# A graph-attention and mixture-of-experts kernel: a one-hot comparison changes its place and its operand, and the destination products wait for another engine step

**Trace summary.** One profiled execution on the slowest core, in us unless ns is written; L12 is line 12 of the kernel. 1 busy time (PEld: TensorE's weight loads), 2 busy tenths in 40 slices (PEclk: granted clock), 3 DMA queues, 4 the chain that ended last, 5 costly groups with the idle time before them and its releaser, 6 DMA issues.

```text
span 1459.5 us, 24809 instructions
## 1 busy us (share of the span) xinstructions
PE 1307.8 (90%) x7177; PEld 1097.5 (75%) x7177; DVE 1102.3 (76%) x3062; ACT 985.4 (68%) x2522; POOL 834.0 (57%) x886
## 2 busy tenths in 40 slices
PE   5933766799999999999999999999999999999998
PEld 3722444588888888888888888888888878887887
DVE  6735765688888888888888888888887878788543
ACT  3722655477776768676768686767686878787723
POOL 1337777766666666666666665666665656560000
PEclk9966688599999999999999999999999999999999
DMA  9564554444444444444444444444444343474000
GB/s 219 154 186 133 162 181 131 114 130 109 136 111 134 112 133 113 131 115 130 113 132 115 130 117 128 113 131 110 135 115 130 108 137 105 139 92 64 3 17 18
DMA packets 89789, 174.52 MB, mean 120 GB/s; under 512 B 22471, under 2 KB 56081, under 8 KB 89625
## 3 DMA queue, kind: packets, MB, share of 16 engines
q0 software_dynamic: 40448, 111.89, 30.1%
q1 hardware_dynamic: 48103, 60.78, 13.6%
q10 hardware_dynamic: 1106, 0.27, 0.1%
HBM read 159.26 MB, written 14.43 MB: 119 GB/s over the span
## 4 chain that ended last, share of the span: by engine, by line
PE 50%; DVE 21%; ACT 11%; issue 5%; POOL 4%; ACTq 2%; DMA 1%; DVEq 0%; POOLq 0%
PE agg_ps L1153 14%; PE ob L1226 14%; PE hb L1180 11%; DVE ring L861 5%; POOL ring L753 4%; ACT agg_ps L1387 3%; PE ob L1262 3%; ACT acc L1385 3%; DVE y L990 2%; DVE oh L796 2%; ACTq L662 2%; PE ob L1232 2%; ACT L1398 1%; ACT hT L1411 1%; PE kbank L1110 1%
## 5 line engine op out<-in xcount | busy, mean ns | idle before, releaser
L753 POOL DMA_INDIRECT ring<-table,srcE x832 | 802.0, 964 | 424.6 <-issue 212.9
L1153 PE MATMUL agg_ps<-ring,oh 128*128 128x260 f32 x1664 | 524.5, 413 | 17.3 <-ACT agg_ps L1387 16.1
L1385 ACT COPY acc<-agg_ps x831 | 307.2, 370 | 211.2 <-PE agg_ps L1153 134.4
L1226 PE MATMUL ob<-w_sb,hT 128*125 128x256 f32 x1600 | 409.4, 381 | 7.3 <-DVE y L990 7.0
L1153 PEld LDWEIGHTS agg_ps<-ring,oh 128*128 128x128 f32 x1664 | 299.2, 201 | 66.4 <-ACT agg_ps L1387 27.6
L1226 PEld LDWEIGHTS ob<-w_sb,hT 128*125 128x125 f32 x1600 | 295.7, 187 | 61.2 <-issue 17.3
L1387 ACT COPY agg_ps<-zc 128x260 f32 x832 | 314.7, 378 | 28.6 <-issue 2.3
L861 DVE TENSOR_TENSOR ring<-ring,kbank 128x1024 f32<-128x1024 f32 x208 | 244.7, 1214 | 40.9 <-ACT ring L1403 40.6
L1411 ACT ACTIVATE hT<-hb,b_sb 128x375 f32<-128x375 f32 (+1 forms) x272 | 153.9, 566 | 120.6 <-PE hb L1180 119.8
L990 DVE SCALAR_TENSOR_TENSOR y<-ob,cmb,y 125x256 f32<-125x256 f32 x400 | 188.5, 474 | 56.1 <-PE ob L1226 49.4
L1180 PE MATMUL hb<-xTh,w1l 128*128 128x376 f32 (+1 forms) x544 | 186.2, 423 | 0.0
(11 more groups left out here) (285 smaller groups left out, 1340.8 us busy)
## 6 DMA issues: line engine op xcount, KB each, us to landing
OT<-relb_d SPq DMA_DIRECT2D x52, 512.0 KB
ring<-table,srcE POOLq DMA_INDIRECT x832
y<-in_x_dram SPq DMA_DIRECT2D x50, 125.0 KB
out_dram<-y SPq DMA_DIRECT2D x50, 125.0 KB
table<-hrow SPq DMA_DIRECT2D x25, 227.5 KB
acc<-in_x_dram SPq DMA_DIRECT2D x2, 1568.0 KB
acc<-in_L_ffn_w_dram SPq DMA_DIRECT2D x1, 2048.0 KB, 12.3
w_sb<-in_L_ffn_w_dram SPq DMA_DIRECT2D x1, 2048.0 KB, 11.1
```

Source lines behind the costliest of these rows:

```text
L753: pool.indirect_dma_start(out=rings[b % RING][:, k, :], out_offset=None, in_=table[:, :], in_offset=bass.IndirectOffsetOnAxis(ap=srcE[:, t ...
L1153: T.matmul(bank_of[k // 8][k % 8], oh[:, (4 * b + q) % OHQ, k % 4, :], rings[b % RING][:, k, :], start=False, stop=True, skip_group_check= ...
L1226: t = T.matmul(o[0:Q, 0:D], hT[:, e % 2, f, cols], w2_sb[:, e, f, :], start=f == 0, stop=f == KC - 1)
L1385: A.copy(row_of[h][k % 8], closed[h][k % 8]).then_inc(S["ev"], 1)
```

**Timings so far.**

- time, median of 3: 1461.4 us (1460.66 to 1465.01)
- profiled execution, its own time: 1461.64 us, span 1459.5 us
- TensorE busy, whole span: 1307.8 us (90%)
- TensorE busy, 300 to 800 us: 486.73 us of 500
- VectorE busy, 300 to 800 us: 412.57 us of 500
- ScalarE busy, 300 to 800 us: 373.27 us of 500
- GpSimd busy, 300 to 800 us: 324.94 us of 500
- granted TensorE clock, 300 to 800 us: 1.00
- comparison, L796: 208 of 676 ns, 140.7 us

**Task.**

```python
src, dst = (edge_index[0], edge_index[1])
h = jnp.einsum('ni,hid->nhd', x, W)
e = jnp.einsum('ehd,hd->eh', h[src], a_src) + jnp.einsum('ehd,hd->eh', h[dst], a_dst)
e = jnp.where(e > 0, e, 0.2 * e)
e_max = jax.ops.segment_max(e, dst, num_segments=N)
alpha = jnp.exp(jnp.minimum(e - e_max[dst], 20.0))
alpha_sum = jax.ops.segment_sum(alpha, dst, num_segments=N)
msg = (alpha / (alpha_sum[dst] + 1e-08))[:, :, None] * h[src]
out_h = jax.ops.segment_sum(msg, dst, num_segments=N)
x = x + out_h.reshape(N, H * D) @ W_out
...
# for each expert e, on tokens = layernorm(x):
hid = jax.nn.gelu(tokens @ w1[e] + b1[e], approximate=False)
out = out + combine[:, e:e + 1] * (hid @ w2[e] + b2[e])
```

**Modification.** The comparison of tiles 8 to 11 (q = 2) takes its ranks from the SBUF copy `iotaR` instead of the PSUM copy in `kbank`, and VectorE does it after the rescale instead of before. With no comparison left that reads `kbank` at that point, TensorE waits ahead of the destination products for the fourth message, the last reader of the bank (it takes its exponentials from there). The first aggregate of a batch waits for the rescale as before; a new wait ahead of tile 8 makes sure of the moved comparison.

```diff
@@ VectorE, onehot(b, q)
                         t0 = b * BT + 4 * q
-                        v.tensor_tensor(oh[:, (4 * b + q) % OHQ], iota_ps.unsqueeze(1).to_broadcast([P, 4, P]),
+                        ranks = iota_ps if q != 2 else iotaR[:, :]
+                        v.tensor_tensor(oh[:, (4 * b + q) % OHQ], ranks.unsqueeze(1).to_broadcast([P, 4, P]),
                                         relE[:, t0:t0 + 4].unsqueeze(2).to_broadcast([P, 4, P]), ALU.is_equal).then_inc(S["oh"], 1)
@@ VectorE, edges(it, k)
                         if k == 15:
-                            onehot(b, 2)
                             if b >= 1:
                                 rescale(b)
+                            onehot(b, 2)
@@ TensorE, d_of_edges(b, half)
                             if b > 0:
-                                pe.wait_ge(S["oh"], QUADS * b - 1)
+                                pe.wait_ge(S["msg"], QUADS * b)
@@ TensorE, aggregate(b, k)
                             else:
                                 pe.wait_ge(S["oh"], QUADS - 1)
+                        elif k == 8:
+                            pe.wait_ge(S["oh"], QUADS * b + QUADS - 1)
                         elif k == 12:
```

**Forecast.** TensorE, busy for 97% of 300 to 800 us, was taken to bound the kernel. Waits of -1.6, -0.8 and -0.5 and +2.4 for the later rescale chain gave about -0.5 us: 1461.0 us, range 1456.5 to 1464.5.

**After the run.** The edit hardly moved the run time (+0.18%).

The changed kernel took 1464.2 us against 1462.0 us for the kernel before (medians of 42 runs each); the ratio is 1.0018, 95% interval 1.0013 to 1.0024. By the ratio it is slower by some 2.6 us (the two medians differ by 2.2 us), inside 0.3%.

The account below looks back on a forecast made before the run.

Parts of the forecast that it names:

- no change: Whole kernel: the time stays within 0.3% of the kernel before, at 1461 us; chance 0.67.
- That VectorE would stand idle ahead of the rescale: Boundary once per group of three blocks: VectorE, doing the rescale first, waits for the batch's last aggregate, about 0.15 us.
- Its size, 0.15 us a boundary and at most 2.4 us in all: Later rescale chain leading to the combine weights TensorE waits on: 16 x 0.15, up to +2.4 us.
- The destination products' wait, -1.6 and -0.8 us: TensorE's wait for the comparison of tiles 8 to 11 goes: -1.6 us in the steady part, -0.8 in the tail.
- The first phase, put at -0.5 us: Before 300 us: the products' gain is mostly spent waiting for gathered rows, leaving a fraction of a microsecond, -0.5 us.
- Ranks from SBUF cost what they did: Comparison of tiles 8 to 11: reading SBUF ranks costs the same, at best 0.05 us per group on the path.
- The rival I named, stalls hidden at the products of all 51 boundaries (1453 us): Destination products: hidden stalls of some 0.15 us each, plus an earlier next chain, give 1453 us; over 0.3% faster: 0.2.

**Why the prediction was right about the path and wrong in its sum.**

The forecast was 1461.0 us, a change of -0.5 us with "no change" at 0.67; measured was +2.6 us, within 0.3% and within the range, but slower beyond the uncertainty. That it fell into the range is in part luck: a cost of 5.4 us, forecast at 2.4, stood against a gain of 2.8 us that came from another part of the change than the one credited. The main cause is the new order on VectorE. With the comparison put back ahead of the rescale, and nothing else undone, the kernel took 0.9981 of the time before instead of 1.0018: the order costs about 5.4 us, and the rest of the change gives back 2.8.

- **That VectorE would stand idle ahead of the rescale, once per group, and so make the combine weights late for TensorE: right.** TensorE's wait for these weights between 300 and 1300 us rose from 2.8 to 8.7 us.
- **Its size, 0.15 us a boundary and at most 2.4 us in all: the step that failed.** I took the last aggregate of the batch, over at 799.18 us, for what releases the rescale. What released it was ScalarE's zero copy of tile 14, which clears a PSUM bank and ended 0.4 us later; in the kernel after VectorE stands 0.67 us. The program waits for both, and at this boundary of the kernel before neither wait was visible, because the comparison covered it: the zero copy ended at 799.62, the comparison at 799.68. (At 1019 us the trace before did show VectorE waiting 0.4 us for that copy.) With the gelu and the register loads that held the copy up moved behind it, the last aggregate did release the rescale, after 0.21 us, and the ratio was 0.9999: about half of the order's cost was back. The other half stayed, and in the profiles the transposes of the weights were still 3.7 us behind those of the old order; no run takes that half apart.
- **Where the time went.** Step by step in the profiles, the new order costs 6.2 us against the kernel that differs only in the order: the transposes of the weights lose 8.0 us, and the aggregates that wait for zero copies, most of them some 7 us later, give 3.0 us of it back. Not in my sum at all were four late boundaries, where the stand of 0.55 us and the comparison lie ahead of the division of the attention sums: their transposes cost 2.1 us more. With the register loads alone moved these 2.1 us came back and the ratio was 1.0003; with the gelu alone moved they did not, and it was 1.0029.
- **What the comparison does behind the rescale.** With the rescale first but the comparison put behind the combine weights the kernel took 0.9993 of the time before, although VectorE stood just as long (9.3 us in 14 cases). Most of the cost lies in stand and comparison in sequence ahead of the weights; 1.8 us against the old order is left, at the edge of the noise.
- **The destination products' wait, -1.6 and -0.8 us: gone as forecast, but with next to no gain.** In the changed kernel the products of three late boundaries came 2.8 us earlier in all, but TensorE lost 0.9 us of it at the aggregates right behind and 1.6 us at the transposes of the combine weights, which VectorE had ready no sooner. With the ranks and the new wait but the old order, the aggregates behind took 2.6 us of it back, as they waited for the rescale. That kernel took 0.9981 of the time before, and the one with the ranks alone 0.9982.
- **The first phase, put at -0.5 us:** at 300 us TensorE was 0.1 us early, while the other kernels of this study lay between 1.5 us early and 0.8 us late there, so the term can be neither confirmed nor refuted.
- **Ranks from SBUF cost what they did: right for the instruction (682 against 673 ns), wrong for the kernel.** Alone they make it 0.18% faster, about 2.6 us. I had the operand at zero. Part of the way is seen: the gathers' issue on GpSimd is stretched now and then, the two engines meet at other points, and a small operation ahead of the combine weights runs in 0.17 us instead of up to 0.40. With that operation alone made immune in the kernel before, the wait fell from 2.8 to 0.4 us and the time was 0.9991, with an interval of 0.9978 to 1.0004. So the source of the gain is not settled.
- **The rival I named, stalls hidden at the products of all 51 boundaries (1453 us):** the runs do not show it; dropping that wait added nothing beyond the ranks.

**What to carry to other kernels.**

When an instruction moves from ahead of a wait to behind it, the price is not the wait that the trace shows but the one that the instruction covered: list every semaphore the second instruction waits for and find when each was reached, by the record of the copy or matmul that raises it. Then ask what stands next on the same engine and on whose path; here the comparison could go behind the combine weights. Sum up all steps of the engine that bounds the kernel, not only the wait that the theory names: of the 8.0 us that the order cost at the transposes 3.0 came back a few microseconds later, and a path that was in no forecast cost 2.1 us. Test each part of a combined change alone: this one held a gain of 2.6 us inside a loss of 2.6 us.

**What the runs showed of the hardware.**

- An operation with a scalar on 125x3 elements on VectorE took 169 or 170 ns in the kernel before where it began 0.42 to 0.50 us after the start of a gather's issue on GpSimd, and 236 to 405 ns where it began 0.54 to 0.70 us after it. In all ten of the long cases it ended 0.94 to 0.95 us after the gather's start, which is when the issue ended: it looks held until GpSimd is done (inferred from these times). The same maximum with two tensors took 160 to 163 ns in all 17 places. The Trainium skill, "SBUF — State Buffer", section "Who interferes with whom", says that VectorE's operations with a scalar can take a port pair shared with GpSimd, and that the loser blocks fully. This trace agrees for the operations that began 0.54 us or more into an issue; those that began 0.42 to 0.50 us into one were not held, though the issue still ran.
- The same section says that a VectorE instruction with two SBUF inputs contends with GpSimd's reads. Of the gather issues that overlap the comparison of tiles 8 to 11, 3 of 66 took over 970 ns with the ranks in PSUM (longest 1012), and 22 of 69 with the ranks in SBUF and nothing else changed (longest 1510). The traces agree with that for the comparison's effect on the issues; the middle one hardly moves (947 against 952 ns).
- Register loads on ScalarE (eight addresses) left it idle for 0.51 us where nothing ran beside them; a gelu of 0.57 us issued ahead of them ran beside them. Where both stood ahead of the zero copy, VectorE's stand stayed at 0.67 us with the gelu moved, fell to 0.55 us with the loads moved, and to 0.21 us with both moved. Where only the loads stood there, moving them ended a stand of 0.55 us.
- In one profiled execution the granted clock fell to its lower level (0.51, of 1.00 full, from 881.9 to 885.3 us) after TensorE had stood 1.17 us for a zero copy, and TensorE's starts slipped by 1.6 us. None of the other eight profiles shows this between 300 and 1450 us.
